# Stage 2 of a four-stage kernel: centroid columns multiplied beside the dense ones for three batches, means from chunk sums, and joined halves

## The chip, the cores and the metric

The kernel runs on one core of one Trainium2 chip. The metric is the device time of one execution in microseconds. The core's engines each work through their own list of instructions in order: TensorE (PE; its weight loads are shown as PEld), VectorE (DVE), ScalarE (ACT), GpSimd (POOL) and SyncE (SP), which only issues DMAs here. They meet at semaphores.

## What is computed

The input `x` has 4 batches of 512 tokens with 512 features. Four residual stages follow each other, each on a layer-normalised `x`:

```python
def _L0_attn_a_ref(x, w1, w2, b2, sparse_mask):
    attn = jnp.einsum('ds,td->st', w1, w2) * sparse_mask
    y = jnp.einsum('bds,st->bdt', x, attn) + b2
    return jax.nn.gelu(y, approximate=False)

def _L0_attn_b_ref(x, Wqkv, bqkv, Wo, bo):
    # one head, d = 128: softmax(q k^T / sqrt(d)) v, then Wo and bo

def _L0_ffn_ref(input, weight, bias, centroids, assignments):
    x = input.reshape(-1, shape[-1])
    dots = jax.nn.softmax(x @ centroids.T / TEMPERATURE, axis=-1)
    hits = dots > THRESHOLD
    query_sel = jnp.any(hits, axis=1)
    cluster_sel = jnp.any(hits, axis=0)
    row_sel = cluster_sel[assignments]
    dense = x @ weight.T + bias
    out = jnp.where(query_sel[:, None] & row_sel[None, :], dense, 0)

x = x + _L0_attn_a_ref(_layernorm(x), ...)     # stage 1
x = x + _L0_ffn_ref(_layernorm(x), ...)        # stage 2
x = x + _L0_attn_b_ref(_layernorm(x), ...)     # stage 3
x = x + _L0_ffn_ref(_layernorm(x), ...)        # stage 4
```

In stages 2 and 4 there are 64 centroids. Which output columns are kept (`row_sel`) depends on the hits of all tokens of all batches, so a whole-stage reduction stands between the stage's products and its result.

## The kernel before, in words

Each batch is four tiles of 128 tokens. The 512 features are four chunks of 128. Every float32 operand of a product is split into a rounded part `hi` and a rest `lo`; a product of one chunk is three matmuls (hi with hi, lo with hi, hi with lo) issued by the helper `products` (the matmul is line 864).

What every engine does, and in which order, is written out in five lists: `PE_ORDER`, `ACT_ORDER`, `DVE_ORDER`, `POOL_ORDER`, `SP_ORDER`. A word such as `dn2.0.3.c120` is the step `dn2` (dense product of stage 2) of batch 0, tile 3, chunks 1, 2, 0. `h0`, `h1` are halves of 256 tokens. Each engine runs its list in order; each step first waits for the steps that it needs, by counts. PSUM has eight banks: four rotate over transposes and the like (`T_KINDS`), four over products (`M_KINDS`). A product that takes a bank first waits for the step that frees the bank's tile of four tiles ago.

The steps that the change and the prediction name:

- `attn`, `last` (from line 915): the weight product `w1 w2` of stage 1. `mask_attn` multiplies by the sparse mask (line 680). `rawhi` (line 510) and `rawlo` (685) split it for batch 0, and wait for all four `last`, since they take over the buffer of `w1`. `colmean` (lines 972, 973) multiplies all four chunks, hi and lo, by a constant matrix, eight matmuls, for the column mean; `center` (711) subtracts it, `ahi` (562) and `alo` (440) split the centred weights for batches 1 to 3.
- `norm` (520) is the layer norm of a tile on ScalarE, after `stats` (700, 701) on VectorE and `rstd` (430 to 434) on GpSimd. `T` (955) are four transposes of a tile; `hi` (552) and `lo` (707) split the result out of the bank.
- `y1`: stage 1's products; then `scaled` (732, 735), `gelu` (575), `x1` (741). Batches 1 to 3 load a transposed `x` (`xt`, line 386 of SP) and split it with `xhi` (558) and `xlo` (445).
- Feedforward weights: loaded as rows, `fstat` and `fmean` give the mean of each row, `fcen` subtracts it (ScalarE), `T.ffn` transposes, `hi.ffn` and `lo.ffn` split.
- `dn2`, `dn4`: dense products, 512 columns, 12 matmuls a tile. `ev2` (594) moves stage 2's result to `y_tok` times `rstd`, `bias2` (473) adds the bias, `blend2`, `masked` (480) and `x2` (755, 760) merge it.
- `cl2`, `cl4` (line 1025): centroids as the stationary side, 128 rows (hi and lo) by 256 tokens, eight matmuls a half. `lgev` (583) copies the result, `tc` (961) transposes it back with four transposes, `logit` (797), `lmax` (802, 804), `cexp` (601), `prob` (811 to 821) make the softmax and the hits; `best1`, `bestT` (966), `csel` (831, 833) and `mask` (981) make the column mask.
- `q`, `k`, `v`, `sc`, `pv`, `wo`: stage 3, the first three and `pv` in halves of 256 tokens. `qb` (649), `xb` (493), `blend4` (841), `out` (848) and `store` (SP 356): the end of stage 4.

What stands around the stretches that the prediction walks, in the order lists of before:

```
PE:  last.0 last.1 last.2 last.3 T.x1.0.3 T.x1.0.1 T.x1.0.0 colmean.2 y1.0.3.c201
ACT: norm.1.0.0 norm.1.0.1 norm.1.0.3 rawhi.2 hi.x1.0.3 rawhi.0 rawhi.1 hi.x1.0.0 norm.1.0.2
PE:  bestT.2 dn2.2.3.c3 mask.2         PE:  bestT.4 dn4.3.2.c3 mask.4
SP:  load.xt.3 load.xt.2 load.late
```

## Time and profile before

| | us |
|---|---|
| median of three timed runs | 284.21 (283.50 to 284.87) |
| the profiled execution | 283.48 |
| its span, first to last instruction | 281.7 |
| TensorE busy | 271.4 |
| VectorE busy | 229.5 |
| ScalarE busy | 150.8 |
| GpSimd busy | 147.4 |

The span is what the trace covers; the execution's own time is 1.78 us more. Busy time is the union of an engine's instructions; matmuls overlap each other, so that the mean duration of one is longer than the distance between two, which is called the pitch here. The granted TensorE clock is 1.00 in all forty slices, the 2.4 GHz level.

### The profile page before, as it was taken

How to read it: one execution, taken by the hardware profiler on the slowest of the kernel's cores; microseconds unless marked ns; L12 is line 12 of the kernel's file. 1: busy time of each engine (PE TensorE's matmuls, PEld its weight loads, DVE VectorE, ACT ScalarE, POOL GpSimd, SP SyncE). 2: the span in 40 equal slices, each digit the busy share in tenths (PEclk: the TensorE clock that was granted, in tenths of full speed). 3: DMA queues.
4: the chain of work that ended last, by engine and by line, in shares of the span. 5: the costliest groups of instructions: out<-in, count | busy, mean ns of one | idle time of the engine just before them, and what ended most of it. 6: DMA issues, size and time to landing. Idle time of an engine off the chain costs nothing.

```text
span 281.7 us, 4762 instructions
## 1 busy us (share of the span) xinstructions
PE 271.4 (96%) x1596; PEld 235.6 (84%) x1596; DVE 229.5 (81%) x458; ACT 150.8 (54%) x274; POOL 147.4 (52%) x186
## 2 busy tenths in 40 slices
...
DMA packets 9976, 18.26 MB, mean 65 GB/s; under 512 B 1056, under 2 KB 1568, under 8 KB 9952
## 3 DMA queue, kind: packets, MB, share of 16 engines
...
## 4 chain that ended last, share of the span: by engine, by line
PE 79%; POOL 8%; DVE 6%; issue 4%; ACT 1%; DVEq 1%; POOLq 0%; ACTq 0%
PE m_bank L864 60%; PE t_bank L955 11%; PE m_bank L1025 5%; POOL y_tok L480 3%; DVE x_tok L848 3%; POOL y_tok L493 2%; POOL rstd L431 1%; PE m_bank L856 1%; PE m_bank L915 1%; PE t_bank L961 1%; POOL ve L430 1%; DVE y_tok L841 1%; DVE odd_lo L707 1%; DVE st L700 1%; POOL nbias L434 1%
## 5 line engine op out<-in xcount | busy, mean ns | idle before, releaser
L700 DVE BATCH_NORM_STATS2 st<-x_tok 128x6 f32<-128x512 f32 x64 | 43.6, 681 | 0.5 <-DMA x_tok<-in_L_attn_a_x 0.4
L493 POOL TENSOR_TENSOR y_tok<-y_tok,x_tok 128x512 f32<-128x512 f32 x16 | 20.9, 1329 | 38.3 <-ACT y_tok L649 38.3
L864 PE MATMUL m_bank<-ffn_hi,even_hi 128*128 128x512 f32 x96 | 39.2, 408 | 0.0
L864 PE MATMUL m_bank<-ffn_lo,even_hi 128*128 128x512 f32 x96 | 37.6, 391 | 0.0
L864 PE MATMUL m_bank<-ffn_hi,even_lo 128*128 128x512 f32 x96 | 37.5, 391 | 0.0
L430 POOL TENSOR_SCALAR ve<-mv 128x1 f32<-128x1 f32 (+1 forms) x31 | 9.2, 297 | 39.3 <-DVE mv L701 37.7
L473 POOL TENSOR_TENSOR y_tok<-y_tok,bias_f 128x512 f32<-128x512 f32 x16 | 20.6, 1300 | 16.6 <-ACT y_tok L594 16.6
L864 PE MATMUL m_bank<-odd_hi,wqkv_hi 128*128 128x256 f32 x96 | 27.8, 290 | 1.1 <-ACT y_tok L594 1.1
L864 PE MATMUL m_bank<-odd_lo,wqkv_hi 128*128 128x256 f32 x96 | 27.1, 283 | 0.0
L864 PE MATMUL m_bank<-odd_hi,wqkv_lo 128*128 128x256 f32 x96 | 27.1, 282 | 0.0
L431 POOL TENSOR_TENSOR rstd<-ve,half 128x1 f32<-128x1 f32 (+1 forms) x31 | 23.6, 762 | 2.6
L520 ACT ACTIVATE xn_odd<-x_tok,nbias,rstd 128x512 f32<-128x512 f32 x20 | 16.2, 815 | 12.7 <-POOL nbias L434 12.7
L552 ACT ACTIVATE even_hi<-t_bank 128x512 fp32r<-128x512 f32 x24 | 14.1, 597 | 16.3 <-PE t_bank L955 8.5
L487 POOL TENSOR_TENSOR x_tok<-x_tok,bo 128x512 f32<-128x512 f32 x16 | 20.6, 1302 | 2.9 <-ACT xn_odd L520 2.9
L864 PEld LDWEIGHTS m_bank<-ffn_lo,even_hi 128*128 128x128 f32 x96 | 18.0, 188 | 4.0
L707 DVE TENSOR_TENSOR odd_lo<-t_bank,odd_hi 128x512 fp32r<-128x512 f32 x28 | 18.6, 680 | 3.1 <-ACT odd_hi L552 3.1
L864 PEld LDWEIGHTS m_bank<-ffn_hi,even_hi 128*128 128x128 f32 x96 | 18.1, 188 | 3.0
L864 PEld LDWEIGHTS m_bank<-ffn_hi,even_lo 128*128 128x128 f32 x96 | 18.1, 189 | 2.8
L707 DVE TENSOR_TENSOR even_lo<-t_bank,even_hi 128x512 fp32r<-128x512 f32 x24 | 16.1, 681 | 5.0 <-ACT even_hi L552 4.9
L864 PEld LDWEIGHTS m_bank<-odd_hi,wqkv_hi 128*128 128x128 f32 x96 | 18.3, 190 | 1.6 <-ACT y_tok L594 1.3
L864 PE MATMUL m_bank<-attn_hi,odd_hi 128*128 128x512 f32 x48 | 19.6, 407 | 0.0
L864 PE MATMUL m_bank<-attn_lo,odd_hi 128*128 128x512 f32 x48 | 18.8, 392 | 0.0
...
## 6 DMA issues: line engine op xcount, KB each, us to landing
...
x_tok<-in_L_attn_a_x SPq DMA_DIRECT2D x3, 1024.0 KB, 11.3
xn_odd<-in_L_attn_a_xt SPq DMA_DIRECT2D x2, 1024.0 KB, 6.1
...
y_tok<-in_L_attn_a_sparse_mask SPq DMA_DIRECT2D x1, 1024.0 KB, 9.2
xt_other<-in_L_ffn_weight SPq DMA_DIRECT2D x1, 1024.0 KB, 11.3
```

The costliest lines, as they stand in the source:

```text
L430: link(pool.tensor_scalar(ve[:, i:i + k], mv[:, i:i + k, 1], EPS, None, ALU.add))
L431: ins = pool.tensor_tensor(rstd[:, i:i + k], ve[:, i:i + k], half[:, 0:k], ALU.pow)
L473: pool.tensor_tensor(y_tok[:, n, :], y_tok[:, n, :], bias_f[:, :], ALU.add).then_inc(done[kind], 1)
L487: pool.tensor_tensor(x_tok[:, n, :], x_tok[:, n, :], bo[:, :], ALU.add).then_inc(done[kind], 1)
L493: pool.tensor_tensor(y_tok[:, n, :], y_tok[:, n, :], x_tok[:, n, :], ALU.add).then_inc(done[kind], 1)
L520: act.activation(xn_odd[:, t, :], x_tok[:, n, :], ACT.Identity, bias=nbias[:, i:i + 1], scale=rstd[:, i:i + 1]).then_inc(done[kind], 1)
L552: act.activation(split_of(what, b, t)[0], bank_view(what, bank_of("T", *key)), ACT.Copy).then_inc(done[kind], 1)
L700: link(dve.bn_stats(st[:, at % 2, :], x_tok[:, n, :]))
L707: dve.tensor_tensor(lo, bank_view(what, bank_of("T", *key)), f32(hi), ALU.subtract).then_inc(done[kind], 1)
L864: ins = pe.matmul(bank, a, w, start=(first and n == 0), stop=(last and n == count - 1))
L955: ins = pe.transpose(bank[:, c * r:(c + 1) * r], blk, ident[0:r, 0:r])
L1025: ins = pe.matmul(bank[:, tokens], cen_hl[:, c, :], a[:, c, tokens], start=(c + h == 0), stop=(c == KC - 1 and h == 1))
```

## The change

`MERGED` names batches 0, 1 and 2 of stage 2. For these, `dn2`, `cl2`, `lgev`, `tc` and `logit` give way to `dw2`: centroid and dense weights lie side by side in `cf_hi` and `cf_lo` (64 + 512 = 576 columns), and a tile's product is made in two halves of 288 columns, each in a bank of its own. `evw2` moves a half out: the first to a buffer `wide` (64 logits and 224 dense columns), the second to `y_tok`. `lmax` and `cexp` read the logits from `wide`, already scaled. `bias2` becomes two additions. Batch 3 keeps the old form; so does stage 4.

The feedforward weights are now loaded transposed (the host's layout changes), so `T.ffn`, `fstat`, `fmean` and `fcen` go. Means come from chunk sums: `asum` and `fsum` add the four chunks on GpSimd, `shi`/`slo` and `fshi`/`fslo` split the sums, and `colmean` and `ffnmean` are two matmuls each. `fcent` (VectorE) subtracts, `fhi` (ScalarE) and `flo` (GpSimd) split.

`q`, `k`, `v` of batches 1 to 3, all `pv`, and `cl4` of batches 0 to 2 are issued as one product of 512 tokens (`h01`). The last dense tile of stage 4 is made, blended, merged and stored in two halves of 256 columns. The warm-up has 4 rounds and not 6. All five order lists are new. The core of the diff:

```diff
-WARM = 6
+WARM = 4
+MERGED = {(2, 0), (2, 1), (2, 2)}
+WIDE = (NC + D) // 2
 PE_ORDER
+attn.0.0 attn.0.2 attn.0.1 attn.1 attn.2 last.0 last.1 last.2 T.x1.0.2 T.x1.0.0 last.3 T.x1.0.1 y1.0.2.c0
+y1.0.0.c0 T.x1.0.3 y1.0.1.c0 y1.0.3.c0 colmean y1.0.2.c1 y1.0.0.c1 y1.0.2.c32 y1.0.0.c23 ffnmean y1.0.3.c2
+y1.0.1.c2 y1.0.3.c31 y1.0.1.c13 y1.1.2.c02 T.x2.0.2 T.x2.0.0 T.cen.0.0 y1.1.0.c2 y1.1.2.c3 T.x2.0.1 y1.1.0.c1
...
+y1.1.3.c10 y1.1.0.c3 y1.1.3.c23 y1.1.0.c0 y1.1.2.c1 y1.1.1.c3 T.x2.0.3 y1.1.1.c210 T.x2.1.2 dw2.0.0.1
+y1.2.3.c201 y1.2.2.c1 y1.2.3.c3 T.x2.1.3 y1.2.2.c203 dw2.0.2.0 y1.2.1.c0132 dw2.0.1.0 dw2.0.2.1 dw2.0.0.0
...
+T.x2.3.0 dw2.1.0.1 dw2.2.3.0 dw2.2.1.0 dw2.2.0.0 dw2.2.2.0 cl2.3.h1 cl2.3.h0 dw2.2.1.1 tc.2.3 dw2.2.0.1
+dn2.3.1.c2 dw2.2.2.1 dn2.3.1.c103 bestT.2 mask.2 dn2.3.0.c230 dn2.3.2.c10 dn2.3.3.c3 dn2.3.0.c1 dn2.3.2.c2
...
+dn4.3.2.c3 dn4.2.1.c03 dn4.3.0.c30 bestT.4 mask.4 dn4.3.0.c21 dn4.3.2.c120 dn4.2.1.c21 dn4.3.1.c1023 dn4h.3.3.1
+dn4h.3.3.0
 ACT_ORDER
+w2hi.0 w1hi.0 w1hi.1 w2hi.1 w2hi.2 w1hi.2 w2hi.3 w1hi.3 norm.1.0.0 norm.1.0.2 hi.x1.0.0 rawhi.1 norm.1.0.1
+rawhi.0 hi.x1.0.2 norm.1.0.3 hi.x1.0.1 rawhi.2 hi.x1.0.3 rawhi.3 shi fshi ahi.0 xhi.1.2 ahi.1 xhi.1.0 ahi.2
 DVE_ORDER
+mask_attn.0 mask_attn.1 mask_attn.3 mask_attn.2 rawlo.0 lo.x1.0.0 lo.x1.0.2 lo.x1.0.1 stats.1.1.2 stats.1.1.1
+stats.1.1.3 lo.x1.0.3 slo rawlo.1 rawlo.3 center.0 rawlo.2 fslo center.2 center.1 scaled.0.2 scaled.0.0 cstat
...
+lmax.4.3 blend4.2.2 blend4.2.3 prob.4.3 best1.4 csel.4 out.1.2 out.0.0 out.0.2 out.0.1 out.0.3 out.1.0 out.1.1
+out.2.2 blend4.3.2 blend4.3.0 blend4.2.1 out.3.0 out.1.3 out.2.1 out.2.0 blend4.3.1 out.2.3 out.3.1
+blend4h.3.3.0 out.3.2 blend4h.3.3.1 outh.3.3.0 outh.3.3.1
 POOL_ORDER
+rstd.1.0.0 rstd.1.0.2 rstd.1.0.1 rstd.1.0.3 asum.1 fsum.1 asum.2 fsum.2 asum.3 fsum.3 alo.0 xlo.1.2 xlo.1.0
+cmean alo.2 alo.1 flo.2 alo.3 xlo.1.3 flo.0 flo.1 flo.3 xlo.1.1 rstd.1.1 xlo.2.3 xlo.2.2 xlo.2.1 rstd.1.2
 SP_ORDER
+load.ffn load.b2 load.x.1 load.xt.1 load.cen load.x.2 load.x.3 load.small load.bias load.xt.2 load.late
+load.xt.3 store.0.0 ...
 program
+        cf_hi = sb("cf_hi", [P, KC, 2 * NC + D], F32R)
+        cf_lo = sb("cf_lo", [P, KC, NC + D], F32R)
+        wide = {2: w2_raw, 4: xt_other}
                     elif b == 2:
-                        sp.wait_ge(*done_at("T", *[("ffn", 0, t) for t in every]))
+                        sp.wait_ge(*done_at("flo"))
+                elif kind == "asum":
+                    k, = key
+                    pool.wait_ge(*done_at("mask_attn", (k,)))
...
+                    pool.tensor_tensor(a_sum, attn_f[:, 0, :] if k == 1 else a_sum, attn_f[:, k, :],
+                                       ALU.add).then_inc(done[kind], 1)
+                elif kind in ("bias2", "bias4") and (int(kind[4]), key[0]) in MERGED:
...
+                    pool.wait_ge(*done_at(f"evw{stage}", (b, t, 0)))
+                    pool.tensor_tensor(y_tok[:, n, 0:D - WIDE], wide[stage][:, t, NC:WIDE], bias_f[:, 0:D - WIDE], ALU.add)
+                    pool.wait_ge(*done_at(f"evw{stage}", (b, t, 1)))
+                    pool.tensor_tensor(y_tok[:, n, D - WIDE:D], y_tok[:, n, D - WIDE:D], bias_f[:, D - WIDE:D],
+                                       ALU.add).then_inc(done[kind], 1)
+                elif kind in ("evw2", "evw4"):
...
+                    if h == 0 and (stage, b - 1) in MERGED:
+                        act.wait_ge(*done_at("cexp", (stage, b - 1)))
+                        act.wait_ge(*done_at(f"bias{stage}", (b - 1, t)))
+                    dst = y_tok[:, n, D - WIDE:D] if h else wide[stage][:, t, 0:WIDE]
+                    act.activation(dst, bank_of(f"dw{stage}", *key)[:, 0:WIDE], ACT.Identity,
+                                   scale=rstd[:, i:i + 1]).then_inc(done[kind], 1)
+                elif kind == "colmean":
+                    bank = bank_for("colmean")[:, :]
+                    pe.wait_ge(*done_at("slo", ()))
+                    pe.matmul(bank, mean_of[:, :], a_sum_hi, start=True, stop=False)
+                    pe.matmul(bank, mean_of[:, :], a_sum_lo, start=False, stop=True).then_inc(done[kind], 1)
+                    if kind in ("dw2", "dw4"):
...
+                        pe.wait_ge(*split("x" + kind[2], b, [t]))
+                        ins = products(bank[:, 0:WIDE], [((hi[:, c, cols], lo[:, c, cols]),
+                                                          (cf_hi[:, c, NC:][:, wides], cf_lo[:, c, wides])) for c in range(KC)])
```

## Rows read from the trace of the kernel before

**Rows 1.** The page's first part: busy us (share of the span) and instructions.
```profile
PE 271.4 (96%) x1596; PEld 235.6 (84%) x1596; DVE 229.5 (81%) x458; ACT 150.8 (54%) x274; POOL 147.4 (52%) x186
```
**Rows 2.** Busy time by stretch: stretch, length, busy us of each engine, clock, DMA.
```profile
30.00:50.00 20.00, 20.00 (x105) 16.41 (x104) 17.31 (x33) 14.20 (x26) 10.46 (x11) 1.00 0.77 270
130.00:140.00 10.00, 8.88 (x75) 8.68 (x74) 8.52 (x15) 4.05 (x7) 9.19 (x13) 1.00 0.01 2
270.00:282.00 12.00, 6.92 (x30) 5.05 (x28) 9.17 (x15) 0.00 (x0) 0.00 (x0) 1.00 0.82 308
```
**Rows 3.** TensorE's waits: who was waited for, us in total, times, longest.
```profile
PE m_bank L864 <- ACT y_tok L594: 1.1, 1, 1.1
PE m_bank L981 <- issue: 1.1, 1, 1.1
...
PE m_bank L864 <- DVE y_tok L841: 0.2, 1, 0.2
```
**Rows 4.** The chain that ended last: start us, us, what, number.
```profile
8.53 8.16 PE m_bank L864 x36
...
18.93 2.23 PE m_bank L864 x9
...
57.80 0.95 PE m_bank L1025 x8
...
62.48 0.44 PE t_bank L961 x4
...
173.63 1.43 PE m_bank L864 x12
```
**Rows 5.** Timeline of stage 1's start: start us, us, engine, line, operation, idle before.
```profile
6.37 0.64 ACT L505 ACTIVATE even_hi<-y_tok 128x512 fp32r<-128x512 f32 x1 [0.19 <-DMA y_tok<-in_L_attn_a_w]
...
22.57 0.37 SPq L386 DMA_DIRECT2D xn_odd<-in_L_attn_a_xt  x1
...
26.47 1.31 POOL L440 TENSOR_TENSOR attn_lo<-y_tok,attn_hi 128x512 fp32r<-128x512 f32 x1
...
29.61 0.63 ACT L558 ACTIVATE odd_hi<-xn_odd 128x512 fp32r<-128x512 f32 x1 [1.55 <-DMA xn_odd<-in_L_attn_a_xt]
```
**Rows 6.** Groups by line and shape, VectorE and ScalarE: busy us, mean ns.
```profile
L700 DVE BATCH_NORM_STATS2 st<-x_tok 128x6 f32<-128x512 f32 x64 | 43.6, 681 | 0.5 <-DMA x_tok<-in_L_attn_a_x 0.4
...
L701 DVE BATCH_NORM_AGGREGATE mv<-st 128x2 f32<-128x6 f32 x64 | 11.6, 182 | 2.2
...
L594 ACT ACTIVATE y_tok<-m_bank,rstd 128x512 f32<-128x512 f32 x16 | 10.8, 685 | 10.6 <-PE m_bank L864 10.6
...
L552 ACT ACTIVATE cen_hl<-t_bank 128x256 fp32r<-128x256 f32 x1 | 0.4, 364 | 0.0
```
**Rows 7.** Timeline around the two mask products.
```profile
116.52 0.27 PE L966 MATMUL t_bank<-ident,best 128*64 128x128 f32 x1
...
116.83 0.28 DVE L831 TENSOR_REDUCE csel<-t_bank 64x1 f32<-64x128 f32 x1 [1.75 <-PE t_bank L966]
...
117.15 0.23 DVE L833 TENSOR_SCALAR csel<-csel 64x128 fp32r<-64x128 f32 x1
...
264.46 1.33 DVE L833 TENSOR_SCALAR csel<-csel 64x128 fp32r<-64x128 f32 x1
```
**Rows 8.** Timeline of the tail.
```profile
266.40 6.34 DVE L848 COPY_PREDICATED x_tok<-m_bank,y_tok 128x512 f32<-128x512 int32 x10
...
276.76 0.39 PE L864 MATMUL m_bank<-ffn_lo,odd_hi 128*128 128x512 f32 x1
...
277.86 1.32 DVE L848 COPY_PREDICATED x_tok<-m_bank,y_tok 128x512 f32<-128x512 int32 x2
```
**Rows 9.** Timeline of VectorE, two merges of stage 2.
```profile
129.42 1.09 DVE L760 SCALAR_TENSOR_TENSOR x_tok<-y_tok,qsel,x_tok 128x512 f32<-128x512 f32 x1
...
131.63 0.73 DVE L760 SCALAR_TENSOR_TENSOR x_tok<-y_tok,qsel,x_tok 128x512 f32<-128x512 f32 x1
```
**Rows 10.** DMA issues by line: KB each, median us to landing.
```profile
xt_other<-in_L_attn_a_xt SPq DMA_DIRECT2D x1, 1024.0 KB, 5.5
```

More of the change, by code:

```diff
@@ L59 @@
+dn4.3.2.c3 dn4.2.1.c03 dn4.3.0.c30 bestT.4 mask.4 dn4.3.0.c21 dn4.3.2.c120 dn4.2.1.c21 dn4.3.1.c1023 dn4h.3.3.1
+dn4h.3.3.0
 """
 ACT_ORDER = """
-w2hi.0 w1hi.0 w2hi.1 w1hi.1 w2hi.2 w1hi.2 w2hi.3 w1hi.3 norm.1.0.0 norm.1.0.1 norm.1.0.3 rawhi.2 hi.x1.0.3
-rawhi.0 rawhi.1 hi.x1.0.0 norm.1.0.2 rawhi.3 fcen.0 hi.x1.0.1 hi.x1.0.2 fcen.1 ahi.1 fcen.2 fcen.3 ahi.2 xhi.1.1
-gelu.0.3 ahi.3 xhi.1.3 gelu.0.1 gelu.0.0 ahi.0 hi.ffn.0.0 xhi.1.0 xhi.1.2 hi.x2.0.3 hi.ffn.0.3 gelu.0.2
-hi.ffn.0.2 gelu.1.1 hi.ffn.0.1 hi.x2.0.0 gelu.1.3 ccen hi.x2.0.2 hi.x2.0.1 xhi.2.1 gelu.1.2 xhi.2.0 gelu.1.0
@@ L110 @@
-lo.x4.3.1 stats.4.3.1 prob.4.2 logit.4.3 lmax.4.3 blend4.2.1 prob.4.3 blend4.2.2 best1.4 blend4.2.0 csel.4
-blend4.2.3 out.0.1 out.0.0 out.0.2 out.2.1 out.1.1 out.0.3 out.1.0 out.1.3 out.1.2 out.2.0 blend4.3.2 blend4.3.0
-out.2.2 out.2.3 blend4.3.1 out.3.0 out.3.1 blend4.3.3 out.3.2 out.3.3
+w2lo.0 w1lo.0 w1lo.1 w2lo.1 w2lo.2 w1lo.2 w2lo.3 w1lo.3 stats.1.0.0 stats.1.0.2 stats.1.0.1 stats.1.0.3
+mask_attn.0 mask_attn.1 mask_attn.3 mask_attn.2 rawlo.0 lo.x1.0.0 lo.x1.0.2 lo.x1.0.1 stats.1.1.2 stats.1.1.1
@@ new lines @@
+bias2.0.3 latelo.3 latehi.4 xlo.3.0 latelo.4 rstd.2.1 bias2.0.2 latelo.2 bias2.0.0 bias2.1.3 rstd.2.2 bias2.1.2
+bias2.0.1 rstd.2.3 bias2.1.1 bias2.1.0 bias2.2.1 bias2.2.2 bias2.2.0 rstd.3.0.1 rstd.3.0.0 masked.1.2 rstd.3.0.3
+masked.1.1 rstd.3.0.2 masked.2.2 masked.1.0 masked.2.0 rstd.3.1.2 rstd.3.1.1 masked.1.3 rstd.3.1.0 rstd.3.1.3
+bias2.2.3 masked.2.1 bias2.3.2 rstd.3.2.0 masked.2.3 rstd.3.2.2 bias2.3.3 bias2.3.0 masked.3.0 rstd.3.2.1
+rstd.3.2.3 bo.0.2 bo.0.0 masked.3.2 bias2.3.1 bo.0.1 masked.3.3 masked.3.1 bo.1.2 bo.0.3 rstd.3.3.2 rstd.3.3.0
@@ L171, in products_order @@
             bank[tile] = len(rotating)
-        taken[tile] += 1 if kind not in PARTS or kind == "colmean" else len(str(key[-1])) - 1
+        taken[tile] += 1 if kind not in PARTS or kind in ("colmean", "mT") else len(str(key[-1])) - 1
         if taken[tile] == PARTS.get(kind, 1):
```

374 lines of the change are left out of this document (245 added, 129 removed).

## The prediction

> **What bounds the kernel now.** I read the page's first part, the busy time by stretch, the waits of TensorE, then the chain of waits and the timeline. TensorE is busy 271.4 of 281.7 us [rows 1]; it idles only before its first instruction, in 130 to 140 us (1.1, one wait for a freed bank) and before the second mask product (1.1), and stops about 4.5 us before the end [rows 2, 3]. The granted clock is 1.00 throughout. So before the tail the kernel is TensorE's instruction stream, and a step is worth what it takes out of that stream, less every wait that it opens. The tail after the second mask is another regime: VectorE copies 10 tiles in 6.34 us without a gap, and its last copy ends about 2.5 us before the last store has landed [rows 8].
>
> The profiled execution took 283.48 us, 1.78 more than its span; the median of the timed runs is 284.21, 0.73 above it. I sum against 283.48 and add 0.73.
>
> **TensorE's stream.** Pitches, from the chain: 36 products of 512 columns in 8.16, so 0.2267 us each; 8 of 256 columns in 0.95 and 12 in 1.43, so 0.119; four transposes 0.44 [rows 4].
>
> Dense and centroids, batches 0 to 2. Removed: 12 tiles of 12 products at 0.2267 (32.6), six centroid halves of 8 (5.7), three groups of four transposes (1.3): 39.7. Added: 24 halves of 12 products of 288 columns. No row has 288 columns. The rows around it, 0.119 and 0.2267, bound the 288 products between 34.3 and 65.3 us; 256 is the nearer row, and the slope between the rows (0.42 ns a column) adds 0.0134 for 32 columns: 0.1327, so 38.2. Gain 1.4. Each 0.005 us of error in that pitch moves it by 1.4.
>
> Means. The column mean goes from 8 products to 2 (-1.36), the four feedforward transposes of 0.44 go (-1.75), two products for its mean come (+0.45): -2.7.
>
> Joined halves. Nine of q, k, v (batches 1 to 3) and four pv: 24 products of 0.119 become 12 of 0.2267, 2.86 against 2.72, so 13 x 0.14 = -1.8. Three cl4: 3 x (1.90 - 1.81) = -0.3. The last tile in two halves gives back 0.1.
>
> In sum -6.1 us of TensorE time. Two warm-up rounds fewer earn nothing: TensorE would start its first product some 0.6 earlier, but the second chunk needs w2lo.1, which now comes behind w1hi.1, whose data landed only at 6.4 [rows 5]; w1hi.1, w2hi.1 and w2lo.1 at 0.6 each put the second chunk at 8.4, about where it begins today (8.5 [rows 4]).
>
> **The new waits, by walking the orders with the rows' durations** (copies on ScalarE about 0.5 apart, VectorE's 0.6, GpSimd's 1.3 [rows 5, 6]).
>
> Start of stage 1. Today three normalised tiles are ready when the last weight product ends (16.5), and the first y1 product starts at 18.93 [rows 4]. Now norm.1.0.1 stands behind rawhi.1, which waits for all four `last`. With two transposes ahead of it, last.3 ends at 17.4 to 17.6, rawhi.1 goes at 17.65, the norm ends at 19.0, and TensorE idles 1.6 before T.x1.0.1. rawhi.0 ends at 19.5, then VectorE does rawlo.0, lo.x1.0.0, lo.x1.0.2 to 21.45; y1.0.2 starts there, after 2.0 more of idling. Three `stats` of 0.86 stand before lo.x1.0.3, so y1.0.3 starts at 25.3 instead of 24.0: 1.3. Together 4.9, against 0.6 today: +4.3. The chunk sums run on GpSimd from 17.1 to 24.7 (six adds of 1.3), shi and slo end at 25.85, and the column mean at 26.0 finds them ready: they cost nothing by themselves, but rest on work that hides them (four y1 chunks), with 0.2 us to spare. By this walk y1.0 and both means end at 35.3, where today y1.1 starts at 33.0; that is +2.2 with 2.2 of the work saved already.
>
> GpSimd from 31 to 47. alo, xlo and the four new flo (1.3 each, twelve ops) and rstd.1.1 run without a gap. alo.3 ends near 39.0, and y1.1.2 waits 0.4 for it. The load xt.2 now waits on SP for flo.3 (44.1), queued ahead of `late` and xt.3; by today's load into the same buffer (5.5 us to land [rows 10]) its data are there at 49.6, xhi.2.3 and xlo.2.3 bring 51.55, and TensorE wants y1.2.3 at 51.1: 0.5. Together +0.9. Its slower neighbour, xt.1, issued at 22.57, was first used at 29.61 [rows 5].
>
> Batches 0 to 2 of the wide halves. Each half is evicted by ScalarE; its rows for 256 and 512 columns are 0.36 and 0.69 [rows 6], a half needs about 0.4 every 1.6. GpSimd's bias add becomes two instructions, between 1.3 (one of 512) and 2.6 for both; I take 1.4. In the walk each of the four product banks is free before TensorE comes back, the narrowest being bias2.0.1, some 4 us early. Two activation table loads drop out of ScalarE, where none is on the path. Cost 0.
>
> The masks. bestT.2 is now followed at once by mask.2. Between them lie the 0.27 of the transpose and VectorE's 0.28 and 0.23, of which today a dense chunk covers most [rows 7]: +0.7. At mask.4 the same happens, but today TensorE idles 1.1 there and 0.2 later for a bank [rows 3]: -0.6. The wait for ACT at 134 (1.1) goes, since q, k, v find other banks, and T.x3.0.2, behind masked.1.2 and masked.1.1 on GpSimd, is 0.3 late: -0.8.
>
> The tail. From the start of wo.3.3 I walk to mask.4 at 21.75 us and TensorE's end at 32.5. VectorE then has 15 copies of 0.63, 4 blends of 0.71 and four half operations of about 0.4: 13.7 from 22.3, so 36.05, plus 2.4 for the last store. The end lies 6.0 behind TensorE's instead of 4.5: +1.5, because one blend more is left after the mask. The half stores hide nothing here.
>
> The shared port. The row at 129.42 shows a VectorE operation with two inputs in SBUF taking 1.09 beside GpSimd's adds, 0.73 two microseconds later; csel took 1.33 instead of 0.23 at 264.46 as GpSimd's adds began [rows 7, 9]. So rawlo.0, now beside the chunk sums, can come 0 to 1.3 late, on the path; in the row the delay was the rest of the running add, and by the walk fsum.1 is nearly over: +0.3. The Trainium skill states this as an exclusive lock held for the full instruction (SBUF — State Buffer, section "SBUF: two separate sides"); by it rawlo.0 could wait one whole add, 1.0 us above what I take, and the trace agrees with it as far as these three rows go.
>
> **Sum.** Stream -6.1; start +4.3; GpSimd +0.9; masks and stage 3 +0.7 - 0.6 - 0.8; tail +1.5; port +0.3. Net +0.2: 283.7 for a profiled execution, 284.4 for the median. A measurement here tells about 0.5% (1.4 us) from no change.
>
> **Rivals.**
> - The start is covered better than walked (faster). For it: TensorE's stream has idled so little up to now, and 4.3 rests on some ten hops of 0.1 and on landings. Against it: the order on ScalarE is fixed, and rawhi can't go before last.3. With half of the start wait and none of the 0.9, -3.0: 281.4. Chance 0.33.
> - GpSimd's queue at 31 to 47 decides (slower). The chain flo.3, SP's wait, xt.2, xhi.2.3, xlo.2.3 has no slack. If flo.3 ends one add later (1.3) and xt.2 takes the 7.0 of xt.1 instead of 5.5, y1.2.3 is 2.8 later, all of it on TensorE, which has nothing else in its order: 287.2. It decides from flo.3 at 43.6 on. For it: today GpSimd is busy 10.5 of the 20 us from 30 to 50 [rows 2], and would now have no slack for 16. Against: ffn_hi and ffn_lo no longer wait for four transposes on TensorE. Chance 0.20.
> - The 288-column product costs more than the interpolation, 0.145 or so: 288 x 0.012 = 3.5, so 287.9. For it: none of its size is in the trace. Against: 256 and 512 lie on one line with a small constant, and weight loads of 0.19 already overlap at a pitch of 0.119. Chance 0.07.
>
> **How the numbers follow.** No measurable change 0.40, with its own range 283.0 to 285.8; faster 0.34 (the first rival and the near edge of my forecast); slower 0.26 (the other two, less what of them would be offset by the first). The first rival's 281.4 and the second's 287.2 make the range 281.0 to 287.4, which leaves out a little under 2 in 10.
>
> **What would show it.** The 24 wide halves at 1.59 us each; TensorE's busy time near 265; idle of 4 to 5 us between 17 and 26; y1.1 starting near 35.3; TensorE waiting at y1.2.3 for odd_lo or not at all; a gap of 0.7 at both masks; VectorE without gaps after mask.4 and about 6 us from TensorE's end to the end. I am wrong if the start gaps are under 2 us (the time is then under 282), or if TensorE waits over 1 us at a place that I don't name.

## The result, and the profile after

The changed kernel takes 289.12 us (median of 6 runs, 288.92 to 290.31), the kernel before on the same chip 284.12 (6 runs): ratio 1.0187, 95% interval 1.0168 to 1.0206. It is 5 us slower; the forecast was 284.4, and the range ended at 287.4. Ratios, here and below, are of the means of the fast executions on one chip; one of 342.1 us of the kernel before and the three slowest of a_nosum are left out of them.

The first part of the page after, and the row of granted clocks in its 40 slices. They answer to [rows 1]:

```profile
PE 269.2 (94%) x1488; PEld 229.9 (80%) x1488; DVE 226.8 (79%) x452; ACT 146.3 (51%) x279; POOL 161.1 (56%) x204
...
PEclk9995999999999999999999999999999999999999
```

TensorE has 108 instructions fewer, but its busy time fell by only 2.2 us, where my sum took 6.1 out. The clock row says why in part: the fourth slice shows 5, so there TensorE ran at 1.2 instead of 2.4 GHz. It was 1.00 throughout before. The span is 287.3, and I set four stretches of it beside the kernel before and beside my walk:

| stretch | before | after | change | my walk |
|---|---|---|---|---|
| to the first product of y1.1 | 33.0 | 39.2 | +6.2 | +2.3 |
| from there to mask.2 | 84.5 | 83.9 | -0.6 | +0.2 |
| mask.2 to mask.4 | 148.4 | 147.6 | -0.8 | -3.2 |
| mask.4 to the end | 15.8 | 16.6 | +0.8 | +0.9 |

The last column sorts the terms of my sum into the four stretches; its first and last rows are milestones of the walk, the two between them are good to some 0.3. So the whole loss against the kernel before stands at y1.1, and the stretch between the masks, where the joined halves should have paid, gives almost nothing. Busy time after by stretch of the start (stretch, length, busy us of TensorE, its weight loads, VectorE, ScalarE and GpSimd, clock, DMA share, GB/s):

```profile
16.00:20.00 4.00, 2.83 (x17) 2.10 (x15) 2.43 (x4) 1.89 (x4) 3.63 (x7) 1.00 0.99 364
20.00:24.00 4.00, 1.10 (x5) 0.90 (x6) 3.33 (x6) 2.97 (x6) 4.00 (x4) 0.70 0.05 17
24.00:28.00 4.00, 4.00 (x13) 3.08 (x12) 2.41 (x8) 0.66 (x2) 1.85 (x2) 0.50 0.00 0
```

The first two rows show the idle TensorE, the third a TensorE that is "busy" for 4.00 us and does 13 instructions in them, where [rows 4] has nine products of 512 columns in 2.23. Its timeline there:

```profile
20.32 0.66 PE L1102 MATMUL t_bank<-ident,xn_odd 128*128 128x128 f32 x4 [1.49 <-ACT xn_odd L576]
23.55 0.77 PE L1007 MATMUL m_bank<-even_hi,odd_hi 128*128 128x512 f32 x1 [2.58 <-DVE odd_lo L810]
24.12 0.63 PE L1007 MATMUL m_bank<-even_hi,odd_lo 128*128 128x512 f32 x1
24.54 0.63 PE L1007 MATMUL m_bank<-even_lo,odd_hi 128*128 128x512 f32 x1
```

The first two gaps are those that I walked, 1.49 for the norm (I had 1.6) and 2.58 for rawlo.0 and lo.x1.0.x (2.0); of the third, 1.3 before y1.0.3, only 0.19 is left. After them the products are 0.42 apart instead of 0.227. What fed the second gap, from the timelines of ScalarE, VectorE and GpSimd (start, us, engine, line, operation, idle before; [rows 5] and [rows 9] have their like):

```profile
7.42 0.63 ACT L561 ACTIVATE even_hi<-y_tok 128x512 fp32r<-128x512 f32 x1 [2.33 <-DMA y_tok<-in_L_attn_a_w]
...
20.82 1.43 DVE L786 TENSOR_TENSOR even_lo<-y_tok,even_hi 128x512 fp32r<-128x512 f32 x1 [0.67 <-ACT even_hi L566]
...
20.44 1.27 POOL L470 TENSOR_TENSOR y_tok<-y_tok 128x512 f32<-128x512 f32 x1
21.66 1.72 POOL L479 TENSOR_TENSOR y_tok<-y_tok,xt_other 128x512 f32<-128x512 f32 x1
```

w1.1 landed 1.05 later than in [rows 5], and rawlo.0, with two inputs in SBUF, took 1.43 beside GpSimd's chunk sums. TensorE's waits over the whole run, to set against [rows 3]:

```profile
PE t_bank L1102 <- ACT xn_odd L576: 3.7, 3, 1.5
...
PE m_bank L1007 <- DVE odd_lo L810: 2.6, 1, 2.6
PE m_bank L1129 <- issue: 1.3, 1, 1.3
PE m_bank L1007 <- DVE y_tok L967: 1.2, 2, 1.1
PE m_bank L1129 <- DVE csel L952: 0.7, 1, 0.7
PE m_bank L1007 <- DVE attn_hi L878: 0.4, 1, 0.4
```

Two of the three waits for xn_odd are in stage 3 (timeline of TensorE; the wide halves from the chain of waits, three of them; the last rows are VectorE and TensorE at the tail, beside [rows 7, 8]):

```profile
97.81 1.58 PE m_bank L1007 x12
99.83 1.58 PE m_bank L1007 x12
101.86 1.58 PE m_bank L1007 x12
```
```profile
135.87 0.63 PE L1102 MATMUL t_bank<-ident,xn_odd 128*128 128x128 f32 x4 [1.12 <-ACT xn_odd L576]
147.12 0.63 PE L1102 MATMUL t_bank<-ident,xn_odd 128*128 128x128 f32 x4 [1.12 <-ACT xn_odd L576]
...
269.68 0.88 DVE L952 TENSOR_SCALAR csel<-csel 64x128 fp32r<-64x128 f32 x1
...
276.96 0.50 PE L1007 MATMUL m_bank<-cf_hi,odd_hi 128*128 128x512 f32 x1 [1.07 <-DVE y_tok L967]
```

A wide half of 12 products of 288 columns takes 1.58, so 0.132 a product: the interpolation of 0.1327 holds.

### The profile page after: what moved, and what is told of

Same layout as the page of the kernel before. It is cut to its first block, busy times and chain, and to the rows that moved or that the text cites. A ratio compares the mean times of both kernels' runs of the same rounds, so it can differ in the third digit from the quotient of the medians.

```text
span 287.3 us, 4626 instructions
## 1 busy us (share of the span) xinstructions
PE 269.2 (94%) x1488; PEld 229.9 (80%) x1488; DVE 226.8 (79%) x452; ACT 146.3 (51%) x279; POOL 161.1 (56%) x204
## 3 DMA queue, kind: packets, MB, share of 16 engines
q1 hardware_dynamic: 10096, 17.96, 17.5%
## 4 chain that ended last, share of the span: by engine, by line
PE 56%; issue 16%; POOL 12%; DVE 9%; DMA 3%; ACT 2%; POOLq 1%; DVEq 0%; SPq 0%; ACTq 0%
PE m_bank L1007 45%; PE t_bank L1102 7%; POOL y_tok L549 3%; DMA xt_other<-in_L_attn_a_xt 2%; POOL odd_lo L489 2%; POOL cf_lo L484 2%; PE m_bank L1062 1%; PE m_bank L1194 1%; POOL attn_lo L461 1%; DVE st L801 1%; POOL rstd L452 1%; DMA y_tok<-in_L_attn_a_w 1%; DVE mx L885 1%; DVE x_tok L991 1%; DVE odd_lo L810 1%
## 5 line engine op out<-in xcount | busy, mean ns | idle before, releaser
L1007 PE MATMUL m_bank<-cf_hi,even_hi 128*128 128x288 f32 (+1 forms) x144 | 48.6, 338 | 0.2 <-DVE y_tok L967 0.2
L1007 PE MATMUL m_bank<-cf_lo,even_hi 128*128 128x288 f32 (+1 forms) x144 | 47.1, 327 | 0.0
L1007 PE MATMUL m_bank<-cf_hi,even_lo 128*128 128x288 f32 (+1 forms) x144 | 47.0, 327 | 0.0
L1007 PEld LDWEIGHTS m_bank<-cf_hi,even_hi 128*128 128x128 f32 x144 | 27.1, 188 | 2.2 <-DVE y_tok L967 0.6
L1007 PEld LDWEIGHTS m_bank<-cf_lo,even_hi 128*128 128x128 f32 x144 | 27.0, 188 | 2.0
L1007 PEld LDWEIGHTS m_bank<-cf_hi,even_lo 128*128 128x128 f32 x144 | 27.1, 188 | 1.7
L612 ACT ACTIVATE odd_hi<-t_bank 128x512 fp32r<-128x512 f32 x28 | 16.2, 595 | 17.5 <-PE t_bank L1102 16.0
L1007 PE MATMUL m_bank<-odd_hi,wqkv_hi 128*128 128x512 f32 (+1 forms) x60 | 21.3, 355 | 0.0
L1007 PE MATMUL m_bank<-odd_lo,wqkv_hi 128*128 128x512 f32 (+1 forms) x60 | 20.9, 348 | 0.0
L1007 PE MATMUL m_bank<-odd_hi,wqkv_lo 128*128 128x512 f32 (+1 forms) x60 | 20.8, 346 | 0.0
L1007 PE MATMUL m_bank<-attn_hi,odd_lo 128*128 128x512 f32 x48 | 18.7, 390 | 0.0
```

What stands on the lines that cost most here:

```text
L612: act.activation(split_of(what, b, t)[0], bank_view(what, bank_of("T", *key)), ACT.Copy).then_inc(done[kind], 1)
L1007: ins = pe.matmul(bank, a, w, start=(first and n == 0), stop=(last and n == count - 1))
```

## The experiments

Fourteen kernels ran. Where a kernel is told by its stretches, these are of its profiled execution; "T.x2.0" is the first transpose of stage 2, six products into y1.1 (40.57 in the changed kernel; the first y1.1 product is 1.36 ahead of it).

**a_warm6** sets `WARM = 6` again.

> The changed kernel with 6 warm-up rounds as before, and nothing else. Theory 1 (the granted clock): in the changed kernel the first weight products run at a pitch near 0.43 us until 8.1 us, at the 1.2 GHz level, because TensorE did less before them; with 6 rounds they run at 0.227 from the start, the second chunk begins near 8.5 instead of 9.4, and the time falls by about 1.0 us. Theory 2 (the load): the second chunk waits for w1's second chunk to land (7.4 against 6.4 before), whatever the clock; then the time stays within 0.3 us.

289.65 us (ratio 1.0178, 1.0148 to 1.0209). w1.1 landed at 6.24 this time, but the second chunk of weights still began only at 9.28 (9.44 in the changed kernel), since the first products ran 0.43 apart until about 7.7; T.x2.0 came 0.5 earlier. So neither theory is borne out in its mechanism: six rounds didn't speed up the first products, and the landing wasn't what held the second chunk. The two warm-up rounds are not the loss.

**a_fill** puts products whose result is thrown away into the gaps:

```diff
-last.3 T.x1.0.1 y1.0.2.c0 ... y1.0.1.c0 y1.0.3.c0
+last.3 fill.0.6 T.x1.0.1 fill.0.10 y1.0.2.c0 ... y1.0.1.c0 fill.3.4 y1.0.3.c0
```

> The changed kernel with 6, 10 and 4 extra 512-column products, whose results are thrown away, in TensorE's three gaps of stage 1's start; every real instruction and wait is the same. Theory 1 (the clock fell to the 1.2 GHz level from 21.8 to 28.6 us because TensorE stood idle, and some 13 products and 4 transposes took twice as long): the clock stays at 1.00 there, y1.1 starts about 2.5 us earlier than its 39.2, and the time falls by 2 to 3 us. Theory 2 (the waits for ScalarE and VectorE alone set this stretch, and the slow products lie beside them): no change, or some 0.5 us slower from the extra products.

288.49 us (1.0143, 1.0113 to 1.0173). The same stretch, with the clock held:

```profile
24.00:28.00 4.00, 4.00 (x20) 2.86 (x18) 3.63 (x10) 2.16 (x4) 1.96 (x2) 1.00 0.18 65
```

The waits are the same, T.x2.0 comes at 38.95, 1.6 earlier: that is the price of the low clock. But mask.4 came at 270.66, exactly as in the changed kernel. The 1.6 were given back between the masks, and that needed an explanation.

**a_fill1** fills the first gap alone (`fill.0.6` before T.x1.0.1).

> The changed kernel with six thrown-away products of 512 columns before T.x1.0.1 alone: of its two gaps at the start (1.5 and 2.6 us) only the first is filled. Theory 1 (the clock falls for the two gaps together): the granted clock stays at 1.00 through 24 to 28 us, y1 of batch 1 starts near 37.0, and the median is 287.5 to 288.5. Theory 2 (the second gap is enough by itself): the granted clock falls to 0.5 for some us again, y1 of batch 1 starts at 38.5 to 39.2, median as of the changed kernel, 289.1.

288.41 us (1.0148, 1.0117 to 1.018). The clock fell all the same after the gap of 2.61, for a shorter time (0.89 from 20 to 24 us, 0.69 from 24 to 28); T.x2.0 at 39.44. Neither theory quite: in these profiles one gap costs some of it, and both cost more.

**a_order** takes the waits away instead: norm.1.0.1 ahead of rawhi, last.3 ahead of the transposes, rawlo.0 and the lo steps earlier.

```diff
-T.x1.0.2 T.x1.0.0 last.3 T.x1.0.1 y1.0.2.c0
+last.3 T.x1.0.2 T.x1.0.0 T.x1.0.1 y1.0.2.c0
-norm.1.0.2 hi.x1.0.0 rawhi.1 norm.1.0.1 rawhi.0 hi.x1.0.2
+norm.1.0.2 norm.1.0.1 rawhi.0 hi.x1.0.2 hi.x1.0.0
```

> The changed kernel with the start of stage 1 reordered on three engines: norm.1.0.1 ahead of rawhi, last.3 ahead of the transposes, lo.x1.0.2 and rawlo.0 as soon as they can be, lo.x1.0.3 behind one stats instead of three. Theory 1 (idle and clock in this stretch are what the forecast lost): the first y1 product starts near 20 instead of 23.55, the clock doesn't fall, y1.1 starts 4 to 6 us earlier than 39.2, and the time falls by 4 to 5 us, to about 284.5. Theory 2 (the loss is given back elsewhere: the loads and GpSimd's queue at 31 to 55 set y1.2.3): y1.1 starts earlier, but y1.2.3 stays near 55 and the time falls by under 2 us.

287.73 us (1.0102, 1.0055 to 1.0149). T.x2.0 at 37.90, 2.7 earlier, where theory 1 had 4 to 6. A new gap opened at the column mean (1.6 for slo, the end of GpSimd's chain of sums), and the clock fell there (0.81 and 0.77 in the two stretches of 4 us from 24 to 32). Again 1.6 went between the masks.

**b_join** joins the same halves in the kernel before, each at the place of its second half, with nothing else changed.

> The kernel before, with only the nine q, k, v tiles of batches 1 to 3, the four pv and the three cl4 joined into products of 512 tokens, each at the place of its second half. By the pitches this takes 2.1 us from TensorE's stream; Theory 1: the time falls by 1.5 to 2.1 us. Theory 2 (a joined product has to wait for all four tiles, and the wait takes the gain): within 0.5 us of before or slower.

289.64 us (1.0196, 1.0162 to 1.023), 5 us slower by itself. Its timeline of TensorE:

```profile
148.09 0.47 PE L863 MATMUL m_bank<-odd_hi,wqkv_hi 128*128 128x512 f32 x1 [1.82 <-DVE odd_lo L706]
...
176.38 0.66 PE L954 MATMUL t_bank<-ident,w_raw 128*128 128x128 f32 x4 [1.52 <-DVE w2t_lo L706]
```

A joined product waits for all four tiles' lo where its first half waited for two. And behind the wait of 1.82 the clock fell, as at the start of the changed kernel (b_join by stretch, columns as above):

```profile
148.00:152.00 4.00, 3.91 (x12) 3.16 (x13) 2.85 (x7) 1.56 (x5) 3.83 (x5) 0.66 0.00 0
```

With the 0.91 of the next 4 us that is some 1.7 us of TensorE's work, my estimate from the two clocks. Without an order made for it, joining costs more than its 0.14.

**a_halves** undoes the joins in the changed kernel, two halves side by side at the same place.

> The changed kernel with every joined half undone: each of the nine q, k, v products of batches 1 to 3, the four pv and the three cl4 of batches 0 to 2 is two neighbouring products of 256 tokens again, at the place of the joined one, the half whose tokens are ready first going first. Theory 1 (joining is worth the 2.1 us of TensorE's stream that I counted, in the order written for it): the first y1 product of batch 1 stays at 39.2 and the first product of the second mask moves from 270.7 to about 272.7; the median is about 291.2, ratio to the kernel before 1.025. Theory 2 (joining saves TensorE time but each joined product waits for all four tiles, so that its saving turns into waiting, as when it was done in the old order): the halves cost nothing or gain, median 287.5 to 289.2, and the waits for odd_lo and for xn_odd in 135 to 165 us shrink.

290.16 us (1.0218, 1.0189 to 1.0248), about 1 us over the changed kernel by the medians, though the two intervals overlap. In the order written for them the joins seem to be worth something; the waits at 136 and 147 (1.13 and 1.12) stayed, so they are not the joins'.

**a_both** is a_order with six warm-up rounds, the three attention sums ahead of the feedforward sums on GpSimd, and 5 and 3 thrown-away products.

> The changed kernel with its start put right: norm.1.0.1 ahead of rawhi, last.3 ahead of the first transposes, rawlo.0 and lo.x1.0.2 one step earlier on VectorE, the three chunk sums for the attention weight ahead of those for the feedforward weight on GpSimd, six warm-up rounds, and 5 and 3 thrown-away products of 512 columns where TensorE would idle before y1.0.2 and y1.0.3. Theory 1 (the loss of 5 us is the idle of the start with the low clock that follows it): the granted clock stays 1.00 from 16 to 36 us, the wait of 1.6 for slo at the column mean goes, and y1 of batch 1 starts at 34.5 (before: 33.0, changed: 39.2); if nothing behind takes it back, the median is 284.5 to 285.5. Theory 2 (part of what is won ahead of stage 3 is lost there again, since VectorE is the bound between 150 and 200 us): y1 of batch 1 starts at 34.5 all the same, but the second mask comes only 2 to 3 us earlier than in the changed kernel, and the median is 286.5 to 287.5.

287.78 us (1.011, 1.0068 to 1.0153). In the profile the clock is 1.00 throughout and T.x2.0 comes at 37.69, y1.1 so at 36.3: both theories had 34.5, but 1.3 us of waiting for slo and 1.0 for rawlo stayed. Four executions took 285.65, 287.7, 287.86 and 288.24: two groups. The profiled one is of the upper group, and here is the give-back (VectorE, GpSimd and TensorE of a_both):

```profile
167.81 4.35 DVE L872 SCALAR_TENSOR_TENSOR x_tok<-y_tok,qsel,x_tok 128x512 f32<-128x512 f32 x1
...
166.55 2.57 POOL L536 TENSOR_TENSOR y_tok<-y_tok,rows 128x512 f32<-128x512 f32 x2
169.07 2.54 POOL L543 TENSOR_TENSOR x_tok<-x_tok,bo 128x512 f32<-128x512 f32 x2
...
173.47 0.66 PE L1107 MATMUL t_bank<-ident,w_raw 128*128 128x128 f32 x4 [1.30 <-DVE w2t_lo L810]
```

and the same step in the changed kernel:

```profile
170.79 1.79 DVE L872 SCALAR_TENSOR_TENSOR x_tok<-y_tok,qsel,x_tok 128x512 f32<-128x512 f32 x1
...
169.49 2.55 POOL L536 TENSOR_TENSOR y_tok<-y_tok,rows 128x512 f32<-128x512 f32 x2
171.99 3.02 POOL L543 TENSOR_TENSOR x_tok<-x_tok,bo 128x512 f32<-128x512 f32 x2
```

x2.3.2 needs 0.73 where GpSimd pauses. Its two SBUF inputs meet a run of nine GpSimd adds without a gap (160.27 to 171.6 in a_both). In the changed kernel's profile it got in between two adds (and the add behind it is longer, 3.02 for two); in a_both it was kept out to the end of the run at 171.6, over three adds, and TensorE waits 1.3. The length of this one instruction sorts the kernels that have this order between the masks: 147.5 and 147.6 us from mask.2 to mask.4 with 1.80 and 1.79 (a_warm6, changed), 149.1 to 149.2 with 4.32 to 4.36 (a_fill, a_fill1, a_order, a_both, a_nosum). a_halves, with its joins undone, has 4.23. The two groups of times of a_both lie 2.1 us or more apart, somewhat more than the 1.6 between those stretches; that they are these two cases was not profiled. The Trainium skill (SBUF — State Buffer, section "SBUF: two separate sides") says that whichever starts first holds the pair for its whole instruction while the other blocks; the trace agrees for one add and goes beyond it: nothing there says that the one that waits may be passed over by the next add as well.

**a_nosum** leaves out the six chunk sums: both means are taken over the first chunk, so this part of the computation is missing.

> The changed kernel without the six chunk sums on GpSimd: both means are taken over the first chunk alone (this part of the computation is left out), by the same products. Theory 1 (rawlo.0 took 1.43 us instead of 0.69 since GpSimd's adds hold the memory that it needs, and the GpSimd queue behind is late by its length): rawlo.0 takes 0.7, y1.0.2 starts 0.7 earlier (22.8), alo and xlo come up to 7 us earlier so that the waits of TensorE for GpSimd up to 55 us go; y1 of batch 1 at 37.5 to 38.5, median 287.0 to 288.5. Theory 2 (the collision isn't what makes it long, and TensorE waits for ScalarE and VectorE alone): rawlo.0 stays at 1.4 and the median at 289.

288.34 us over nine executions from 285.25 to 290.01 (ratio without the three slowest 1.0122, 1.0084 to 1.016; the profiled one, 289.7, is among those three). rawlo.0 in its timeline:

```profile
20.85 0.69 DVE L786 TENSOR_TENSOR even_lo<-y_tok,even_hi 128x512 fp32r<-128x512 f32 x1 [0.67 <-ACT even_hi L566]
```

y1.0.2 starts 0.7 earlier, at 22.84, as theory 1 has it, T.x2.0 at 39.68. The collision is 0.74, but not the main part. TensorE's waits for GpSimd were 0.3 in the changed kernel, so there was little to win from those.

**a_port** moves bo.0.3 and bo.1.2 out of that run in a_both.

```diff
-masked.3.1 bo.1.2 bo.0.3 rstd.3.3.2 rstd.3.3.0
+masked.3.1 rstd.3.3.2 bo.0.3 rstd.3.3.0 bo.1.2
```

> a_both with one move on GpSimd: bo.0.3 and bo.1.2 (two adds of 1.3 us) go behind rstd.3.3.2 and rstd.3.3.0, so that the run of seven adds without a gap beside VectorE's x2.3.2 ends 2.5 us earlier. In a_both x2.3.2 (an operation with two inputs in SBUF, 0.75 us where GpSimd pauses) took 4.35 us and ended 0.5 behind that run's last add; TensorE then waited 1.3 for w2t_lo. Theory 1 (VectorE is locked out while GpSimd's adds follow each other, and this is where a kernel with a better start gives 1.6 us back): x2.3.2 takes 1.8 to 2.0, the wait of 1.3 goes, and the median is 1.2 to 1.6 us under a_both's, 286.2 to 286.6. Theory 2 (VectorE was the bound there anyway): x2.3.2 gets shorter, but TensorE waits at another place as long; median 287.5 to 288.

287.87 us (1.0123, 1.0094 to 1.0153): the median didn't fall. In the profile x2.3.2 takes 1.84, the wait for w2t_lo is gone and mask.2 to mask.4 is 148.0 instead of 149.2; but this execution's start, in the same order as a_both's, reached T.x2.0 only at 39.21, not 37.69. The waits there are the same in both, 1.31 before the column mean and 0.98 before the next y1 product; the clock behind them is not (a_both, then a_port):

```profile
28.00:32.00 4.00, 4.00 (x20) 3.27 (x19) 3.68 (x8) 1.79 (x3) 2.26 (x2) 1.00 1.03 393
...
28.00:32.00 4.00, 4.00 (x12) 3.10 (x11) 2.95 (x5) 0.63 (x1) 1.61 (x1) 0.57 1.05 390
```

So the same gaps in the same order can leave the clock up in one execution and bring it down in the next. a_port's six executions fit that: 286.64 and 286.88 us at a mean clock of 1.00, 287.56 to 289.28 at 0.994 to 0.986. The mechanism of the port is shown, its worth in the median is not; the two executions at 1.00 lie about 1 us under a_both's profiled 287.7, which is a hint and no more.

**a_mid** changes the order around the masks alone: rstd.3.0.x and rstd.3.1.0 ahead of the masked adds, a dense chunk in each mask gap.

```diff
-masked.1.2 rstd.3.0.3 masked.1.1 rstd.3.0.2 ... masked.1.3 rstd.3.1.0
+rstd.3.0.3 masked.1.2 rstd.3.0.2 masked.1.1 ... rstd.3.1.0 masked.1.3
-bestT.4 mask.4 dn4.3.0.c21
+bestT.4 dn4.3.0.c2 mask.4 dn4.3.0.c1
```

> The changed kernel with its order changed around the second and fourth stage's masks alone: rstd.3.0.3, rstd.3.0.2 and rstd.3.1.0 go ahead of the masked adds of 1.3 us that they stand behind on GpSimd, with the VectorE steps that follow from it, norm.3.1.0 goes ahead of hi.x3.1.2 on ScalarE, and one dense chunk goes between bestT.2 and mask.2 and between bestT.4 and mask.4. Theory 1 (the two waits of 1.12 us for xn_odd at 136 and 147 us, and the 0.7 and 1.3 at the masks, add up on TensorE): they shrink to 0.5 in all, and the median falls by 3 us, to 286.1. Theory 2 (VectorE and GpSimd are full from 130 to 175 us, and what TensorE no longer waits for there it waits for at odd_lo, attn_hi or w2t_lo): the waits move, the second mask comes 1 us earlier at most, and the median is 288 to 289.

294.09 us (1.0335, 1.0311 to 1.0359), far outside both theories. Four masked adds now follow each other without a gap, where three did, and VectorE's x2 steps fall on them (VectorE, GpSimd, TensorE of a_mid):

```profile
134.41 1.73 DVE L872 SCALAR_TENSOR_TENSOR x_tok<-y_tok,qsel,x_tok 128x512 f32<-128x512 f32 x1
...
133.06 5.47 POOL L536 TENSOR_TENSOR y_tok<-y_tok,rows 128x512 f32<-128x512 f32 x4
...
136.89 0.36 PE L1007 MATMUL m_bank<-odd_hi,wqkv_hi 128*128 128x256 f32 x1 [1.65 <-DVE odd_lo L810]
```

At 171.93 x2.3.2 takes 5.18, and TensorE waits 2.1 for w2t_lo. The clock fell twice more than in the changed kernel: 0.84 from 140 to 144 us, and 0.86 and 0.72 in the two stretches of 4 us behind 176. Moved ahead, rstd.3.0.2 no longer parts masked.1.1 from the three adds behind it.

**a_new** is a_port and a_mid together, with rawlo.1 to rawlo.3 ahead of the statistics.

> a_port and a_mid together, with the start ordered anew once more: rawlo.1, rawlo.3 and rawlo.2 ahead of the three statistics on VectorE, the second chunk of y1.0 taken where TensorE used to wait for the column mean, which now comes behind eight chunks; no thrown-away products but the five ahead of y1.0.2. Theory 1 (the loss is idle at the start, two waits behind GpSimd's queue and one lock-out, and each can be ordered away): y1 of batch 1 starts at 33.5 to 34.5, the waits of TensorE between 120 and 175 us come to under 1 us, and the median is 282.5 to 284, at or under the kernel before's 284.3. Theory 2 (VectorE bounds 140 to 175 us whatever the order): y1 of batch 1 starts as early, but the second mask comes no earlier than in a_port, median 286.

290.88 us (1.0237, 1.021 to 1.0264). Besides a_mid's waits, two rawlo beside the feedforward sums took 3.48 together, and TensorE waited 3.6 for x_tok at y1.1.2, with a clock of 0.59 from 36 to 40 us behind it.

**a_col8** is a_port with the attention mean taken by eight products again, and with the start's order changed to suit: no thrown-away products, rawlo.1 to rawlo.3 ahead of the statistics, the attention sums gone from GpSimd and the feedforward sums behind the last rawlo.

```diff
-T.x1.0.1 fill.0.5 y1.0.2.c0 y1.0.0.c0 T.x1.0.3 y1.0.1.c0 fill.3.3 y1.0.3.c0 colmean
+T.x1.0.1 colmean.0 y1.0.2.c0 y1.0.0.c0 T.x1.0.3 colmean.1 ... y1.0.1.c01 colmean.2 colmean.3
-asum.1 asum.2 asum.3 fsum.1 fsum.2 fsum.3
+fsum.1 fsum.2 fsum.3
```

> a_port with the attention weight's column mean taken again by eight products, as in the kernel before, and with no thrown-away products: colmean.0 stands in TensorE's order where the start idles ahead of y1.0.2, colmean.1 behind T.x1.0.3, the others behind eight y1 chunks; the three GpSimd sums for the attention weight and its shi and slo are gone, rawlo.1 to rawlo.3 stand ahead of three statistics on VectorE, and GpSimd begins the feedforward sums only behind the last rawlo. The feedforward mean, the wide halves and the joined halves stay as changed. Theory 1 (the six products saved at the start were hiding its hops, and the sums that take their place on GpSimd lock VectorE out; 1.36 us of TensorE were bought with more than 3): no rawlo takes over 0.8, TensorE's idle from 17 to 34 us comes to under 1 us, y1 of batch 1 starts at 33.0 to 34.0 instead of 36.3, and the median is 284.0 to 285.0, at the kernel before's 284.3. Theory 2 (VectorE is full from 24 to 36 us, and y1 of batch 1 waits for x1.0 whatever stands ahead of it): TensorE waits 2 us or more for x_tok at y1.1.2, which starts at 35.5 to 36.5, and the median is 286.5 to 288.

285.19 us (1.0037, 1.0024 to 1.0051). Theory 1, past its bounds by 0.1 and 0.2 us. TensorE and VectorE at the start of a_col8:

```profile
19.14 0.50 PE L1129 MATMUL t_bank<-even_hi,mean_of 128*128 128x512 f32 x1 [0.20 <-DVE even_lo L787]
19.79 0.47 PE L1008 MATMUL m_bank<-even_hi,odd_hi 128*128 128x512 f32 x1
...
34.12 0.50 PE L1008 MATMUL m_bank<-attn_hi,odd_hi 128*128 128x512 f32 x1 [0.78 <-DVE x_tok L854]
...
22.21 1.28 DVE L787 TENSOR_TENSOR even_lo<-y_tok,even_hi 128x512 fp32r<-128x512 f32 x2
```

y1.1 begins at 34.1 instead of 39.2, no rawlo collides, and the clock stays at 1.00. Six products more, 4 us less. The 4 us are not the products' alone: a_order's order had already brought y1.1 to 36.5. And no run has this order with the two-product mean and no collision, so what the six products in the gaps bring, and what the absent sums and the moved rawlo, isn't separated.

**a_s3** is a_col8 with two moves at the start of stage 3, **a_best** adds a chunk before mask.4 and moves one statistic.

```diff
-T.x3.0.2 q.0.h0 k.0.h0
+q.0.h0 T.x3.0.2 k.0.h0
-hi.x3.1.2 norm.3.1.0
+norm.3.1.0 hi.x3.1.2
```

> a_col8 with two changes of order at the start of stage 3: on TensorE T.x3.0.2, which waited 1.12 us for ScalarE, goes behind q.0.h0, which needs only the tiles 0 and 1; on ScalarE norm.3.1.0 goes ahead of hi.x3.1.2, which waits for the last product of batch 0. Theory 1 (TensorE's stream is the bound there, and the two waits of 1.12 us are its loss): both go, the second mask comes 1.8 to 2.2 us earlier, and the median falls from 285.2 to about 283.2, under the kernel before. Theory 2 (from 148 us on the stretch is set by VectorE and GpSimd, which start from the mask, and TensorE's waits at 136 and 147 us are slack that it would otherwise spend later): new waits for attn_hi, odd_lo or w2t_lo take their place by 175 us, and the median is 284.8 to 285.5.

> a_s3 with one dense chunk between bestT.4 and mask.4 (0.68 us, in place of the idle of 1.3 at the mask) and stats.1.1.3 behind x1.0 on VectorE instead of ahead of it (TensorE waited 0.8 for x_tok at y1.1.2). Theory 1 (each is a wait on TensorE's stream): 1.4 us under a_s3. Theory 2 (the tail behind the mask is VectorE's, and the start's 0.8 goes to the next wait for GpSimd's attn_lo): only the 0.6 at mask.4 shows, and less than that in the end.

a_s3: 284.37 us (1.0013, 0.9997 to 1.0029), a_best: 284.7 (1.0017, 1.0002 to 1.0031). TensorE of a_s3:

```profile
130.77 0.36 PE L1008 MATMUL m_bank<-odd_hi,wqkv_hi 128*128 128x256 f32 x1 [0.37 <-DVE odd_lo L811]
134.99 0.36 PE L1008 MATMUL m_bank<-odd_hi,wqkv_hi 128*128 128x256 f32 x1 [0.67 <-DVE odd_lo L811]
144.04 0.63 PE L1108 MATMUL t_bank<-ident,xn_odd 128*128 128x128 f32 x4 [0.17 <-ACT xn_odd L577]
```

Of the 2.24 us of waits 1.04 came back as waits for odd_lo and 0.17 stayed; mask.2 to mask.4 is 146.9, 0.9 under a_col8. Both theories hold by half. In a_best the chunk at mask.4 halves the wait there, and TensorE waits as much more for y_tok behind it (1.75 instead of 1.0): that end is VectorE's. The moved statistic left the wait for x_tok at y1.1.2 at 0.78, so theory 2 has it. a_s3 is level with the kernel before, a_best and a_col8 are above it by 0.2 and 0.4%; no version beat it.

## Why the prediction was wrong

For a profiled execution I had 283.7, and it took 289.1. By the table the 5.4 us are 3.9 at the start and 2.4 between the masks, less 0.8 in the stretch that lies between and 0.1 at the end.

**Start of stage 1 (+4.3, with the means' -1.36 beside it): the step that failed.** It had y1.1 at 35.3; it came at 39.2. The idle gaps of 1.6 and 2.0 were walked nearly right (1.49 and 2.58); what I had at nothing is the clock that they leave behind. Of the 3.9 us:

- 1.4 between the first y1 product and y1.0.3 (5.2 us instead of 3.85). This is the clock. I priced the gaps as idle time alone, and wrote that the clock is 1.00 throughout as if that were given. Nine products at 0.43 instead of 0.227 are 1.8, and the four transposes between them took 0.71 instead of 0.35 (a_col8). Together that is 2.2, but it stands where I had 1.3 of waiting, of which 0.2 was left. The price is what a_fill shows, which holds the clock at the same waits: 3.6 us for this piece, so 1.6.
- 2.1 ahead of the first y1 product (23.55 instead of 21.45). The last weight product ended at 18.66 instead of 17.5, since the second chunk of weights began at 9.44 instead of 8.4; rawlo.0 took 0.74 more beside GpSimd's adds (a_nosum: 0.69 without the sums), where I had 0.3; the rest, some 0.5, is four transposes and hops. w1.1 landed 1.05 later than before, but that doesn't explain the late chunk by itself: a_warm6 had it 1.2 earlier and began at 9.28. The chunk begins between 8.4 and 9.6 in the profiles of the changed kernel and those made from it, at 8.37 and 8.59 in the two others; whether the change has a share in it stays open.
- 0.4 behind y1.0.3, open.

**Means (-2.7): the arithmetic was right and the meaning wrong.** The products went, but they had stood where TensorE had little else to do. In [rows 4] 2.24 us lie between the last weight product and y1, and I had found only 0.6 of idling in them without asking what filled the rest: transposes and colmean.2. a_col8 puts the products back and gains 4 us against the changed kernel, some of it by its order. Against a_port, which differs in the start only, it is 2.7 by the medians and 2.4 by the ratios; there too the order differs, and four of a_port's six executions ran with the clock down for a while. Against its two at 1.00 it is 1.5 to 1.7. That the version with more products is the faster one is shown; how much of its gain is the products' own is not.

**Dense and centroids (-1.4), GpSimd's queue (+0.9).** The pitch is 0.132, so the term stands and the third rival is out. The chain of waits shows GpSimd's way as I described it, flo.3 to the load to the wait at y1.2.3, only 3 us later, and the wait is 0.3 instead of 0.5. y1.1 to mask.2 gave 0.6 instead of costing 0.2. That goes with the late start and is no merit of the change: a_col8, which reaches y1.1 at 34.1, waits 0.43 for attn_lo and 0.34 for odd_lo there, near my 0.9.

**Joined halves (-2.1), masks and stage 3 (-0.7).** I had the stretch between the masks at -3.2, and it was -0.8. The joins are worth about 1 us here (a_halves, within the noise of two medians), and nothing or less where the order isn't made for them (b_join). The wait for T.x3.0.2, which I had at 0.3, was 1.12, with two rstd behind masked adds on GpSimd; the second of 1.12 (norm.3.1.0 behind hi.x3.1.2, which waits for the last product of batch 0) and 0.4 for attn_hi I hadn't seen. At mask.4 TensorE waits 1.33, where I had 0.7: csel took 0.88 there (1.33 in the kernel before), and my 0.7 is reckoned with 0.23. These four are 2.9, against the 2.4 that the stretch is off. The prediction named a wait of over 1 us at a place that it doesn't name as a sign of being wrong, and the one at 147 is such a wait. From 143 to 173 us VectorE is busy 28.0 and GpSimd 27.7 of 30 us, and in a_s3 the stretch gave back about half of what TensorE saved.

**Tail (+1.5).** The walk from mask.4 to the end, 16.7 us, was right (16.6 against 15.8). That is +0.9, not +1.5: TensorE ended later too, since it waits 1.1 for VectorE.

**Rivals.** The first (a better start) was the opposite of what came. The second gave 287.2 for a chain that cost 0.3: the change came out slower, but not for its reason. The port, which I priced at one add at most, stayed under one add in the changed kernel (0.74 for rawlo.0, 1.06 for x2.3.2); in a_both it cost more, over three adds.
